# An eight-core graph block kernel: dummy products, separate adjacency loads, small steps on other engines, a new order

## The chip, the cores and the metric

The kernel runs on all 8 cores of one Trainium2 chip. Each core gets 16 of the 128 graphs and all weights; the cores exchange nothing. The metric is the device time of the slowest core in microseconds (us); the span is the time from a core's first instruction to its last. The engines are TensorE (PE), VectorE (DVE), ScalarE (ACT), GpSimd (POOL) and SyncE (SP, which here issues the transfers).

## The reference

For every graph, with nodes n = 128 and features F = 256, four blocks follow each other, each with a residual sum and a layer norm. All are kept in float32 accuracy.

```
x1 = LN(x + GCN(x, adj))           three layers: adj @ (x @ W) + b, relu after the first two
x2 = LN(x1' + HYP(x1'))            H = (adj != 0); K = H diag(1/edge size) H^T; D = 1/(H w), w = adj row 0
                                   h = relu(D K x1' W1^T + b1); h = LN(h); y = D K h W2^T + b2; y + x1' (x1' = x1)
x3 = LN(x2 + ATT(x2, adj))         p = softmax over nodes of sum_m adj * (q k^T)/8; p * v
y  = LN(x3 + relu(DIF(x3, adj)))   alpha = adj * exp(leaky(s_i + s_j)); three hops with alpha / row sum
```

The edge size is the number of nonzero entries of a column of adj. The steps of GCN are called ax, h1, s2, as2, s3 and gcn in the kernel, those of HYP k, kx, widen, turn_h, narrow and mix, those of ATT x2T, attend, ak, score and prob, those of DIF x3T, s_y2, s_row, y01, hop1 and hop2.

## The kernel before

**Tiling.** The 16 graphs of a core are worked on as 8 pairs (G = 2). A step is one function, called with the pair p; it works on both graphs at once ([128, 512] or so), or on one of them (`widen0`, `widen1`). Products whose operands were split run as three passes of `float32r` operands (hi x hi, lo x hi, hi x lo: L550 to L552), the others as plain float32 products, which stand in the trace as two instructions each. For a split ACT writes the `_hi` part (L811) and DVE or POOL subtracts it to get the `_lo` part (L1042 on DVE, L1285, L1310, L1323, L1328 on POOL).

**Order.** Each engine has a plan: a table step -> due times of the 8 pairs (`PE_PLAN`, `ACT_PLAN`, `DVE_PLAN`, `POOL_PLAN`, `SP_PLAN`). Only the order of the numbers counts: `in_order` sorts them, and the engine issues its steps in that order and no other. So a step whose operand is late holds up all that stand behind it on its engine. The stages of up to four pairs overlap on PE in this way.

**Banks.** PSUM has 8 banks. `take` gives every PE step the next bank in turn; it waits until the reader of the step that had this bank 8 turns before is done (table `read`). For ax that reader is `ax_lo` on DVE.

**Waits.** `after(engine, signal, p)` makes the engine wait until the step behind the signal is done for pair p. `loaded` counts the two transfers of a pair, adjT and x, together: whoever needs one waits for both.

**Steps that the text speaks of.**
- Before its first step PE multiplies the identity by itself (L796), WARM_UP times; each of these products is two instructions.
- `setup_b1`, `setup_bk`, `setup_b3_b2` spread bias rows over the partitions by products with a single row (or three) of ones. `setup_w2_sums` (PE), its copy on ACT, `setup_spread` on SP (a store and two broadcast loads) and `setup_w2c` on DVE (`w2_centre`, L1003 and L1004, four instructions of 128x256 with both tensors in SBUF) make the centred weights that narrow needs.
- `incidence` (DVE, L1078) makes H of a pair, `edge_sum` (L1082), `edge_floor` (L1086) and `edge_inv` (L1091) make 1/edge size, `weight` (L1097) copies w next to it, `inc_w` (POOL, L1317) multiplies; PE's k takes the result.
- Every layer norm (five of each pair: ln0, lnh, ln1, ln2, ln3) is stats (L1021) and moments (L1026) on DVE, then `variance` on DVE (L1031 adds eps, L1034 negates the mean), then `root` on POOL (L1334 the power -1/2, L1338 the shift), then the scaling on ACT (L851).
- `s_col` (DVE, L1201) adds a constant to a 128x2 column, which `edge` on ACT takes as bias (L948).
- SP issues the loads of pairs 0 to 3 and of the weights in a fixed order; then `SP_PLAN` orders loads 4 to 7, the spread and the stores. A load of pair p waits until x_in of pair p - 4 was read (L479 and L480).

Of the kernel before, what the change touches and what calls it, by code (L numbers as in the profile page):

```python
# [69 lines left out]
ACT_PLAN = {  # L70
    "setup_w1": 6.40,
    "ax_hi": (6.93, 12.26, 15.85, 23.05, 27.80, 38.23, 46.98, 57.47),
    "setup_b1": 7.43,
    "setup_b3_b2": 7.92,
    "adjT_hi": (8.42, 8.86, 27.41, 49.94, 58.99, 71.50, 83.13, 103.40),
    "setup_w2": 9.21,
    "h1": (10.25, 16.35, 24.46, 29.70, 38.72, 47.97, 55.14, 66.68),
    "setup_w3": 11.73,
    "setup_bk": 12.76,
    "s2": (14.45, 22.56, 29.20, 34.95, 47.47, 60.40, 71.84, 85.10),  # L80
    "k": (17.83, 19.93, 36.45, 54.83, 71.19, 82.82, 105.91, 113.00),
    "setup_w2_rows": 18.14,
    "h2": (18.45, 25.94, 33.47, 42.77, 52.86, 63.53, 79.80, 97.52),
    "setup_hyp_w1T": 20.24,
    "s3": (23.96, 31.69, 45.31, 50.39, 63.04, 78.28, 88.61, 116.63),
    "setup_w_qkv": 28.29,
    "norm0": (32.40, 44.24, 59.34, 61.97, 86.49, 102.33, 113.31, 131.50),
    "kx_hi": (35.96, 49.45, 65.51, 76.01, 93.59, 106.22, 116.14, 136.11),
# [21 lines left out]
DVE_PLAN = {  # L110
    "incidence": (5.43, 9.25, 14.15, 26.83, 35.69, 51.88, 73.70, 84.72),
    "setup_w1": 7.07,
    "ax_lo": (7.83, 12.90, 16.49, 23.69, 30.44, 39.37, 47.61, 58.69),
    "edge_sum": (8.43, 10.64, 17.09, 31.20, 38.04, 52.41, 82.96, 86.89),
    "edge_floor": (8.88, 12.62, 17.54, 36.84, 54.39, 64.75, 90.83, 95.71),
    "edge_inv": (9.09, 14.55, 27.24, 38.53, 59.37, 67.94, 91.04, 98.73),
    "weight": (9.17, 14.63, 27.92, 28.91, 38.37, 76.04, 103.46, 110.37),
    "setup_w2": 9.88,
    "h1_lo": (11.87, 18.36, 26.08, 31.53, None, None, None, None),
    "setup_vectors": 13.50,  # L120
    "setup_w3": 14.71,
    "deg_floor": (18.28, 28.08, 37.51, 55.93, 83.29, 83.61, 116.00, 116.08),
# [1303 lines left out]
```

## Time and profile before

| | |
|---|---|
| median of 3 runs | 240.04 us (239.77 to 240.5) |
| the profiled execution: time | 239.75 us |
| its span on the slowest core (core 1) | 238.0 us |
| spans of the 8 cores | 235.5 to 238.0 us |
| busy: PE / DVE / ACT / POOL | 220.6 / 176.0 / 143.7 / 114.1 us |
| PE's weight loads (PEld) | 202.5 us |

Times in the profile count from the span's start. A line number is that of the kernel's source. A timeline row gives start, length, engine, line, operation, output and inputs, the form, and how many instructions were merged; in brackets stands how long the engine had been idle and what ended it. A busy PE is not a PE at its peak, since matmuls are pipelined: the distance from one start to the next tells more than the length.

### The profile page before, as it was taken

Reading aid. Unit: us, or ns where it says so; the run is one execution under the profiler, and the core shown is the slowest. Engines: PE = TensorE matmul, PEld = TensorE weight load, DVE = VectorE, ACT = ScalarE, POOL = GpSimd, SP = SyncE. Lnnn points to the kernel's source line nnn. Section 1 sums busy time; section 2 is a strip of 40 time slices with the busy share of each in tenths; the row PEclk is TensorE's granted clock in tenths of the full one; section 3 lists DMA queues with packets and bytes.
Section 4 is the critical chain, followed back from the end, with each engine's and each line's share of the span. In section 5 each row is a group of like instructions: output and inputs, shape, how many; then the busy total and the mean of one; then the engine's idle time right before and its main releaser. Section 6 shows DMA issues by size and latency. Waiting matters only on the chain. (4 is left out here: it accounts for less than half of the span.)

```text
span 238.0 us, 4864 instructions; the slowest of 8 cores (235.5 to 238.0 us)
## 1 busy us (share of the span) xinstructions
PE 220.6 (93%) x1472; PEld 202.5 (85%) x1472; DVE 176.0 (74%) x592; ACT 143.7 (60%) x311; POOL 114.1 (48%) x153
## 2 busy tenths in 40 slices
PE   4979999995999999999999999999999999999850
PEld 3678999995999998999899999898999989888740
DVE  0145366839685788988888889987899867994883
ACT  2164788555568835657465727756465776787714
POOL 1015268549259263885555124437085343525542
PEclk9999999999799999999999999999999999999997
DMA  5992224201000000000000000000000100111013
GB/s 118 314 295 93 66 61 55 66 3 44 22 1 3 0 1 3 1 3 0 1 3 0 0 3 1 0 0 4 1 4 0 44 3 9 36 44 47 1 45 132
DMA packets 8441, 9.11 MB, mean 38 GB/s; under 512 B 856, under 2 KB 7263, under 8 KB 8416
## 3 DMA queue, kind: packets, MB, share of 16 engines
q1 hardware_dynamic: 8404, 8.80, 12.7%
q8 instruction: 12, 0.20, 0.4%
q14 instruction: 13, 0.11, 0.2%
q10 hardware_dynamic: 12, 0.01, 0.0%
HBM read 6.70 MB, written 2.10 MB: 37 GB/s over the span
## 5 line engine op out<-in xcount | busy, mean ns | idle before, releaser
L1334 POOL TENSOR_TENSOR ln_rstd<-ln_var_eps,neg_half 128x2 f32<-128x2 f32 x32 | 22.8, 712 | 36.3 <-DVE ln_var_eps L1031 35.9
L851 ACT ACTIVATE x<-x,ln_shift,ln_rstd 128x256 f32<-128x256 f32 x48 | 26.1, 593 | 7.7 <-POOL ln_shift L1338 7.5
L550 PE MATMUL bank<-w2c_hi,hT_hi 128*128 128x256 f32 x64 | 19.0, 297 | 0.0
L551 PE MATMUL bank<-w2c_lo,hT_hi 128*128 128x256 f32 x64 | 18.0, 281 | 0.0
L552 PE MATMUL bank<-w2c_hi,hT_lo 128*128 128x256 f32 x64 | 18.0, 281 | 0.0
L1021 DVE BATCH_NORM_STATS2 ln_stats<-x 128x6 f32<-128x256 f32 x48 | 17.7, 411 | 0.0
L1360 POOL TENSOR_TENSOR y<-y,bk_sum 128x512 f32<-128x512 f32 x8 | 10.3, 1285 | 14.3 <-ACT y L811 14.3
L1317 POOL TENSOR_TENSOR incT_w<-incT,edge_inv 128x256 f32<-128x256 f32 x8 | 5.8, 722 | 22.5 <-DVE edge_inv L1091 22.5
L1346 POOL TENSOR_TENSOR x<-x,b_b_rows 128x512 f32<-128x512 f32 x8 | 10.3, 1285 | 8.6 <-DVE x L1187 5.5
L1123 DVE SCALAR_TENSOR_TENSOR h_act<-bank,deg_inv,hyp_b_row 128x512 f32<-128x512 f32 x16 | 11.9, 743 | 3.2 <-issue 2.2
L550 PE MATMUL bank<-w_hop_hi,x3T_hi 128*128 128x512 f32 x32 | 14.0, 436 | 0.0
L550 PE MATMUL bank<-hyp_w1T_hi,kxT_hi 128*128 128x512 f32 x32 | 13.4, 417 | 0.0
L1042 DVE TENSOR_TENSOR axT_lo<-bank,axT_hi 128x512 fp32r<-128x512 f32 x8 | 5.5, 687 | 10.2 <-ACT axT_hi L811 10.2
L551 PE MATMUL bank<-w_hop_lo,x3T_hi 128*128 128x512 f32 x32 | 12.7, 395 | 0.0
L551 PE MATMUL bank<-hyp_w1T_lo,kxT_hi 128*128 128x512 f32 x32 | 12.6, 395 | 0.0
L552 PE MATMUL bank<-hyp_w1T_hi,kxT_lo 128*128 128x512 f32 x32 | 12.6, 395 | 0.0
L552 PE MATMUL bank<-w_hop_hi,x3T_lo 128*128 128x512 f32 x32 | 12.6, 395 | 0.0
L811 ACT ACTIVATE y<-bank 128x512 f32<-128x512 f32 x16 | 9.5, 591 | 5.0 <-PE bank L552 4.8
L905 ACT ACTIVATE h_act<-h_act 128x512 f32<-128x512 f32 x16 | 10.0, 624 | 3.9 <-DVE h_act L1123 3.9
L1334 POOL TENSOR_TENSOR lnh_rstd<-lnh_var_eps,neg_half 128x2 f32<-128x2 f32 x8 | 5.5, 693 | 13.9 <-DVE lnh_var_eps L1031 13.9
L550 PEld LDWEIGHTS bank<-w2c_hi,hT_hi 128*128 128x128 f32 x64 | 12.1, 189 | 0.1
L551 PEld LDWEIGHTS bank<-w2c_lo,hT_hi 128*128 128x128 f32 x64 | 12.1, 189 | 0.1
(181 smaller groups left out, 838.9 us busy)
## 6 DMA issues: line engine op xcount, KB each, us to landing
x_in<-in_x SPq DMA_DIRECT2D x8, 256.0 KB, 4.1
out<-y SPq DMA_DIRECT2D x8, 256.0 KB, 2.2
adjT<-in_adjT SPq DMA_DIRECT2D x8, 128.0 KB, 2.4
x<-in_w SPq DMA_DIRECT2D x3, 256.0 KB, 5.9
qkv<-in_w_hop SPq DMA_DIRECT2D x2, 384.0 KB, 9.5
h_act<-in_hyp_w1T SPq DMA_DIRECT2D x1, 512.0 KB, 8.9
y<-in_hyp_w2T SPq DMA_DIRECT2D x1, 512.0 KB, 9.9
w_qkv_raw<-in_w_qkv SPq DMA_DIRECT2D x1, 384.0 KB, 11.6
```

Of the source, the lines that this page charges most:

```text
L550: mm(dst, lhsT[0], rhs[0], start=start, stop=False)
L551: mm(dst, lhsT[0], rhs[1], start=False, stop=False)
L552: return mm(dst, lhsT[1], rhs[0], start=False, stop=stop)
L811: return nc.scalar.activation(dst, src, ACT.Copy)
L851: nc.scalar.activation(buf[p][:, g, :], buf[p][:, g, :], ACT.Identity, bias=shift[n][p][:, g:g + 1], scale=rstd[n][p][:, g:g + 1]).then_in ...
L905: nc.scalar.activation(h_act[p][:, g, :], h_act[p][:, g, :], ACT.Relu).then_inc(relu_sb.sem, 1)
L1021: v.bn_stats(stats[n][p][:, g, :], src).then_inc(stated[n].sem, 1)
L1123: v.scalar_tensor_tensor(h_act[p][:, g, :], bank_of(f"widen{g}", p)[:, 0:DH], deg_inv[p][:, g:g + 1], hyp_b1_row[:], ALU.mult, ALU.add).th ...
L1317: gp.tensor_tensor(incT_w[p][:, :, 0:N], incT[p][:], edge_inv[p][:].unsqueeze(2).broadcast_to([P, G, N]), ALU.mult).then_inc(inc_w_made.se ...
L1334: gp.tensor_tensor(rstd[n][p][:], var_eps[n][p][:], neg_half[:], ALU.pow).then_inc(rooted[n].sem, 1)
L1346: gp.tensor_tensor(x2[p][:], x1[p][:], both(hyp_b2_row), ALU.add).then_inc(xx_half.sem, 1)
L1360: gp.tensor_tensor(y[p][:], y01[p][:, :, 0:F], both(bk_sum[:]), ALU.add).then_inc(y0_made.sem, 1)
```

## The change

1. `WARM_UP` is 9 instead of 3, and `keep_busy` puts 8 more identity products between ax of pair 0 and h1 of pair 0. Their results are overwritten.
2. adjT is loaded and waited for by itself, x by itself; all eight adjT are issued early, those of pairs 4 to 7 behind the weights.
3. `incidence` adds the edge sizes up itself (`accum_out`); `edge_sum` and `edge_floor` go. The number TINY is added to each entry so that no size is zero.
4. `weight` moves from DVE to POOL, and so do the two instructions of `variance`, now at the head of `root`; `s_col` moves from DVE to ACT, at the head of `edge`.
5. All five plans are new. In the early part of PE the three bias products stand behind h1 of pair 0 instead of ahead of ax of pair 0, and k of pairs 0 and 1 come before ax of pair 1. SP does the spread before load 4.

The plans are cut to what the text speaks of:

```diff
-WARM_UP = 3
+WARM_UP = 9
+FILLS = {("ax", 0): 0, ("h1", 0): 8, ("s2", 0): 0}
...
 PE_PLAN = {
-    "setup_b1": 3.47,
-    "setup_bk": 4.33,
-    "setup_b3_b2": 4.77,
-    "ax": (5.63, 10.05, 11.29, 18.68, 24.62, 35.75, 39.43, 56.40),
-    "h1": (8.64, 14.24, 19.54, 26.19, 36.62, 45.37, 51.05, 64.08),
-    "k": (12.15, 18.24, 31.48, 49.04, 69.16, 78.07, 105.27, 112.35),
+    "ax": (5.14, 13.32, 19.16, 25.96, 36.99, 47.32, 59.74, 64.02),
+    "h1": (6.78, 16.89, 24.56, 34.02, 45.91, 51.85, 65.75, 73.96),
+    "setup_bk": 11.58,
+    "setup_b3_b2": 12.01,
+    "k": (12.88, 14.18, 28.40, 33.58, 60.61, 82.55, 112.41, 115.86),
+    "setup_b1": 14.62,
+    "s2": (15.48, 21.75, 29.91, 39.26, 53.26, 62.62, 79.74, 90.51),
...
 DVE_PLAN = {
+    "incidence": (4.09, 7.82, 13.52, 29.79, 40.70, 70.22, 72.84, 92.70),
+    "edge_inv": (8.10, 8.78, 15.64, 31.96, 54.44, 75.13, 96.61, 106.56),
+    "setup_w1": 8.18,
+    "ax_lo": (8.86, 15.72, 22.50, 30.82, 41.33, 50.40, 64.58, 71.38),
...
+    "moments_ln0": (29.59, 39.17, 54.52, 63.80, 79.06, 92.54, 115.40, 132.34),
+    "kx_lo": (39.37, 46.85, 69.62, 80.85, 91.35, 110.93, 127.68, 146.19),
+    "h_pre0": (42.27, 53.78, 76.97, 86.21, 94.82, 117.37, 131.03, 150.74),
+    "stats_h0": (44.34, 62.55, 81.44, 91.95, 101.31, 118.83, 140.13, 155.80),
-    "setup_w2c": 45.80,
+    "setup_w2c": 44.93,
...
 POOL_PLAN = {
+    "adjT_lo": (23.09, 26.33, 37.11, 52.38, 53.20, 75.62, 103.33, 117.40),
+    "x_b3": (24.99, 33.02, 37.93, 54.02, 66.88, 84.07, 104.14, 124.91),
+    "root0": (29.96, 39.54, 55.36, 73.94, 81.05, 94.64, 115.72, 137.80),
+    "xx": (34.36, 59.46, 64.13, 97.66, 122.10, 133.38, 149.70, 172.00),
-    "setup_w2c": 52.50,
+    "setup_w2c": 47.47,
+    "h1_lo": (None, None, None, None, 49.94, 57.30, 70.92, 82.72),
...
 SP_PLAN = {
-    "load": (0.00, 0.01, 0.02, 0.03, 17.82, 25.93, 33.77, 49.62),
-    "setup_spread": 26.93,
+    "load": (0.00, 0.01, 0.02, 22.74, 27.29, 34.40, 39.31, 55.40),
+    "setup_spread": 22.73,
...
-                sp.dma_start(adjTs[p][:], adjT_pairs[p]).then_inc(loaded.of(p), 16)
-                sp.dma_start(x_in[p][:], x_pairs[p]).then_inc(loaded.of(p), 16)
+                sp.dma_start(x_in[p][:], x_pairs[p]).then_inc(x_loaded.of(p), 16)
+
+            def load_adj(p):
+                sp.dma_start(adjTs[p][:], adjT_pairs[p]).then_inc(adj_loaded[p][0], 16)
...
+            for p in range(4, PAIRS):
+                load_adj(p)
...
+            def keep_busy(bank, step, p):
+
+                for _ in range(FILLS.get((step, p), 0)):
+                    mm(bank[:, 0:P], ident[:], ident[:], start=True, stop=True)
...
             def h1(p):
                 bank = take("h1", p)
+                keep_busy(bank, "h1", p)
                 pe.wait_ge(*lo_made["w1"])
                 after(pe, ax_lo, p)
...
             def edge(p):
 
+                act.wait_ge(wa_sb, 2)
+                after(act, s_y2_sb, p)
+                nc.scalar.activation(s_col[p][:], s_y2[p][:, :, 0], ACT.Identity, bias=s_const[:]).then_inc(s_col_made.sem, 1)
                 after(act, s_row_ps, p)
                 after(act, s_col_made, p)
...
             def incidence(p):
-                after(dve, loaded, p)
+
+                dve.wait_ge(*adj_loaded[p])
                 after(dve, k_ps, incT.before(p))
                 after(dve, inc_w_made, incT.before(p))
                 for g in range(G):
-                    v.tensor_scalar(incT[p][:, g, :], adjTs[p][:, g, :], 0.0, None, ALU.not_equal).then_inc(inc_made.sem, 1)
-
-            def edge_sum(p):
-                after(dve, inc_made, p)
-                v.tensor_reduce(edge_size[p][:], incT[p][:], AX.X, ALU.add).then_inc(size_sum.sem, 1)
...
+                    v.tensor_scalar(incT[p][:, g, :], adjTs[p][:, g, :], 0.0, TINY, ALU.not_equal, ALU.add,
+                                    accum_out=edge_size[p][:, g:g + 1]).then_inc(inc_made.sem, 1)
...
+            def weight(p):
+
+                pool.wait_ge(*adj_loaded[p])
+                after(pool, k_ps, incT_w.before(p))
+                gp.tensor_copy(incT_w[p][:, :, N], adjTs[p][:, :, 0]).then_inc(weight_set.sem, 1)
...
             def root(n, p):
 
+                after(pool, aggregated[n], p)
+                gp.tensor_scalar(var_eps[n][p][:], mean_var[n][p][:, :, 1], EPS, None, ALU.add).then_inc(averaged[n].sem, 1)
+                if n in SHIFTED:
+                    gp.tensor_scalar(neg_mean[n][p][:], mean_var[n][p][:, :, 0], -1.0, None, ALU.mult).then_inc(averaged[n].sem, 1)
                 after(pool, averaged[n], p)
                 after(pool, h_w2_made if n == "lnh" else normed[n], rstd[n].before(p))
                 gp.tensor_tensor(rstd[n][p][:], var_eps[n][p][:], neg_half[:], ALU.pow).then_inc(rooted[n].sem, 1)
```

## Rows read from the trace of the kernel before

**Rows 1.** Cores: span, mean granted clock of TensorE.

```profile
core 1: 238.0 us, clock 0.985
...
core 5: 235.5 us, clock 0.992
```

**Rows 2.** Windows, core 1: PE, PEld, DVE, ACT, POOL busy, clock, DMA share, GB/s.

```profile
57.00:60.00 3.00, 0.46 (x4) 0.46 (x4) 3.00 (x4) 1.06 (x3) 2.31 (x3) 1.00 0.45 125
60.00:64.00 4.00, 4.00 (x22) 3.86 (x21) 2.83 (x9) 2.13 (x4) 0.00 (x0) 0.57 0.01 5
...
80.00:220.00 140.00, 139.36 (x933) 128.76 (x933) 118.97 (x422) 87.79 (x195) 68.49 (x95) 1.00 0.03 9
```

**Rows 3.** Timeline of PE, first 27 us.

```profile
1.53 1.65 PE L796 MATMUL bank<-ident 128*128 128x128 f32 x6 [1.53 <-POOL ident L1274]
5.09 2.04 PE L583 MATMUL bank<-rows,ones 1*128 1x512 f32 x2 [1.92 <-DMA rows<-in_hyp_b]
...
9.62 2.08 PE L565 MATMUL bank<-adjT,x_in 128*128 128x128 f32 x8
13.20 0.55 PE L550 MATMUL bank<-axT_hi,w_hi 128*128 128x256 f32 x1 [1.50 <-DVE axT_lo L1042]
...
15.90 3.60 PE L565 MATMUL bank<-adjT,x_in 128*128 128x128 f32 x16
...
19.70 0.36 PE L550 MATMUL bank<-w_hi,h1T_hi 128*128 128x256 f32 x1
...
25.97 1.06 PE L565 MATMUL bank<-adjT,x_in 128*128 128x128 f32 x8
26.78 0.36 PE L550 MATMUL bank<-axT_hi,w_hi 128*128 128x256 f32 x1
```

**Rows 4.** Timeline of SP's queue and DVE in the same stretch.

```profile
3.17 0.43 SPq L481 DMA_DIRECT2D adjT<-in_adjT  x1
...
5.78 0.36 DVE L1078 TENSOR_SCALAR incT<-adjT 128x128 f32<-128x128 f32 x2 [5.78 <-DMA x_in<-in_x]
```

**Rows 5.** The instructions of line 481: issue to landing of adjT.

```profile
DMA to landing us min/median/max: 2.2/2.4/6.9
```

**Rows 6.** Timeline of POOL and DVE, 53 to 60 us.

```profile
53.05 1.29 POOL L1346 TENSOR_TENSOR x<-x,b_b_rows 128x512 f32<-128x512 f32 x1 [3.05 <-ACT x L851]
53.29 5.59 DVE L1004 SCALAR_TENSOR_TENSOR y<-y,vec_cols,w_mean 128x256 f32<-128x256 f32 x4
...
57.34 1.26 POOL L1323 TENSOR_TENSOR h1T_lo<-h1T_raw,h1T_hi 128x512 fp32r<-128x512 f32 x1 [0.15 <-ACT h1T_hi L811]
...
58.81 0.68 DVE L1042 TENSOR_TENSOR axT_lo<-bank,axT_hi 128x512 fp32r<-128x512 f32 x1
```

**Rows 7.** Waits between 50 and 62 us: total, times, longest.

```profile
PE bank L677 <- DVE axT_lo L1042: 2.6, 1, 2.6
```

**Rows 8.** Instructions of four lines: ns min/median/max, first and last start.

```profile
L1187 DVE SCALAR_TENSOR_TENSOR x<-qkv,prob,x x16: 446/476/485, 118.2 to 211.9; 128x256 f32<-128x256 f32 x16
...
L1201 DVE TENSOR_SCALAR s_col<-s_y,s_const x8: 209/461/1280, 149.2 to 222.6; 128x2 f32<-128x2 f32 x8
...
L1078 DVE TENSOR_SCALAR incT<-adjT x16: 201/219/1326, 5.8 to 99.6; 128x128 f32<-128x128 f32 x16
...
L1338 POOL TENSOR_TENSOR ln_shift<-ln_neg_mean,ln_rstd x32: 194/195/497, 39.4 to 234.5; 128x2 f32<-128x2 f32 x32
```

**Rows 9.** Timeline of DVE and POOL, 86 to 92 us.

```profile
86.37 2.02 DVE L1078 TENSOR_SCALAR incT<-adjT 128x128 f32<-128x128 f32 x2
87.02 1.30 POOL L1323 TENSOR_TENSOR h1T_lo<-h1T_raw,h1T_hi 128x512 fp32r<-128x512 f32 x1
```

**Rows 10.** Timeline of POOL, DVE and PE, 219 to 222 us.

```profile
219.41 1.28 POOL L1360 TENSOR_TENSOR y<-y,bk_sum 128x512 f32<-128x512 f32 x1 [2.27 <-ACT y L811]
219.44 1.28 DVE L1201 TENSOR_SCALAR s_col<-s_y,s_const 128x2 f32<-128x2 f32 x1
...
221.75 1.13 PE L782 MATMUL bank<-hop,alphaT 128*128 128x256 f32 x4 [0.79 <-DVE hop L1218]
```

More of the change, by code:

```diff
@@ L77 @@
[L77 to L87, printed above, removed]
@@ new lines @@
+    "k": (13.52, 19.97, 30.57, 40.46, 64.44, 86.40, 113.05, 119.18),
+    "setup_bk": 13.83,
+    "setup_b3_b2": 14.88,
+    "setup_hyp_w1T": 15.38,
+    "setup_w3": 16.29,
+    "setup_b1": 16.82,
+    "s2": (17.31, 25.26, 31.52, 42.30, 55.94, 67.93, 84.65, 92.98),
+    "h2": (20.28, 28.60, 33.79, 50.60, 65.95, 76.97, 93.48, 105.65),
+    "setup_w2_rows": 22.26,
+    "adjT_hi": (22.57, 25.76, 27.74, 37.60, 50.26, 68.42, 83.25, 111.87),
+    "s3": (24.76, 33.08, 39.47, 57.15, 72.44, 82.75, 101.17, 118.69),
@@ new lines @@
+    "norm0": (32.02, 41.23, 62.88, 75.90, 86.71, 99.57, 120.56, 139.77),
+    "kx_hi": (37.11, 45.00, 68.77, 79.95, 90.71, 109.63, 126.78, 145.56),
+    "relu0": (43.06, 55.40, 80.44, 87.77, 100.64, 118.15, 134.52, 151.76),
+    "relu1": (44.46, 60.30, 84.12, 94.96, 105.11, 122.59, 140.84, 159.66),
+    "setup_w2c": 46.38,
+    "hT_hi0": (47.29, 62.38, 83.63, 89.85, 108.55, 121.62, 139.28, 160.66),
+    "hT_hi1": (47.79, 67.43, 85.90, 98.58, 112.22, 125.05, 144.40, 163.33),
+    "setup_w_qkv": 56.43,
@@ L109 @@
+    "setup_hops": 72.93,
+    "setup_w_s": 74.69,
[4 rows of a table added]
+    "exp": (111.41, 123.52, 144.90, 160.19, 170.95, 181.79, 186.38, 198.23),
[4 rows of a table added]
+    "edge": (135.05, 157.63, 164.43, 182.26, 193.04, 202.89, 207.77, 211.52),
[3 rows of a table added]
 }
 DVE_PLAN = {
[L111 to L115, printed above, removed]
@@ new lines @@
+    "weight": (9.16, 9.42, 23.91, 31.64, 57.04, 80.79, 88.38, 106.31),
+    "setup_hyp_w1T": 16.47,
+    "adjT_lo": (23.09, 26.33, 37.11, 52.38, 53.20, 75.62, 103.33, 117.40),
[5 rows of a table added]
+    "root_h": (51.29, 69.56, 87.28, 102.23, 118.21, 127.85, 143.39, 163.99),
+    "h2_lo": (None, None, None, None, 68.22, 78.62, 96.31, 107.30),
+    "root1": (72.27, 92.96, 108.65, 110.32, 136.12, 144.94, 160.25, 178.81),
+    "setup_w_qkv": 85.41,
+    "setup_hops": 88.64,
+    "root2": (120.42, 140.29, 152.45, 167.45, 180.84, 190.10, 195.47, 203.21),
@@ L630, in ax @@
                 bank = take("ax", p)
-                after(pe, loaded, p)
+                keep_busy(bank, "ax", p)
+                pe.wait_ge(*adj_loaded[p])
+                after(pe, x_loaded, p)
                 nodes_mix(bank, x_in[p], adjTs[p]).then_inc(ax_ps.sem, 1)
@@ L645, in s2_ @@
                 bank = take("s2", p)
+                keep_busy(bank, "s2", p)
                 pe.wait_ge(*lo_made["w2"])
@@ L887, in adjT_hi_ @@
             def adjT_hi_(p):
-                after(act, loaded, p)
+                act.wait_ge(*adj_loaded[p])
                 after(act, gcn_ps, adjT_parts.before(p))
@@ L1023, in moments @@
             def moments(n, p):
+                after(dve, averaged[n], mean_var[n].before(p))
                 for g in range(G):
@@ L1026, in moments @@
                     v.bn_aggr(mean_var[n][p][:, g, :], stats[n][p][:, g, :]).then_inc(aggregated[n].sem, 1)
-            def variance(n, p):
-                after(dve, aggregated[n], p)
-                after(dve, rooted[n], var_eps[n].before(p))
-                v.tensor_scalar(var_eps[n][p][:], mean_var[n][p][:, :, 1], EPS, None, ALU.add).then_inc(averaged[n].sem, 1)
-                if n in SHIFTED:
-                    after(dve, shifted[n], neg_mean[n].before(p))
-                    v.tensor_scalar(neg_mean[n][p][:], mean_var[n][p][:, :, 0], -1.0, None, ALU.mult).then_inc(mean_turned[n].sem, 1)
             def measure_rows(n, p, rows):
@@ L1195, in x3T_lo_ @@
                 trailing(flat(x3T[p][1]), bank_of("x3T", p)[:], flat(x3T[p][0]), x3T_lo)
-            def s_col_(p):
-                dve.wait_ge(wa_sb, 2)
-                after(dve, s_y2_sb, p)
-                after(dve, edge_leaky, s_col.before(p))
-                v.tensor_scalar(s_col[p][:], s_y2[p][:, :, 0], s_const[:], None, ALU.add).then_inc(s_col_made.sem, 1)
             def sums(p):
@@ L1248, in _ @@
                 "ax_lo": ax_lo_, "h1_lo": h1_lo_, "h2_lo": h2_lo_, "s3_lo": s3_lo_, "r0": r0, "kx_lo": kx_lo_, "r1": r1,
-                "incidence": incidence, "edge_sum": edge_sum, "edge_floor": edge_floor_, "edge_inv": edge_inv_,
-                "weight": weight,
+                "incidence": incidence, "edge_inv": edge_inv_,
                 "deg_floor": deg_floor_, "deg_rec": deg_rec_, "degree": degree,
                 "x2T_lo": x2T_lo_, "scored": scored_, "max": max_, "prob_inv": prob_inv_,
-                "prob": prob_, "r2": r2, "x3T_lo": x3T_lo_, "s_col": s_col_, "sums": sums,
+                "prob": prob_, "r2": r2, "x3T_lo": x3T_lo_, "sums": sums,
                 "sums_inv": sums_inv_, "hop1": hop1_, "norm3": norm3,
@@ L1300, in x_b3 @@
             def x_b3(p):
-                after(pool, loaded, p)
+                after(pool, x_loaded, p)
                 pool.wait_ge(b3_b2_sb, 1)
@@ L1351, in alpha @@
                 after(pool, edge_exp, p)
-                after(pool, loaded, p)
+                pool.wait_ge(*adj_loaded[p])
                 after(pool, hop2_ps, alphaT.before(p))
@@ L1362, in _ @@
             steps = {
-                "setup_hops": hops_lo, "x_b3": x_b3, "adjT_lo": adjT_lo_, "inc_w": inc_w, "h1_lo": h1_lo_, "h2_lo": h2_lo_,
+                "setup_hops": hops_lo, "x_b3": x_b3, "adjT_lo": adjT_lo_, "weight": weight, "inc_w": inc_w, "h1_lo": h1_lo_, "h2_lo": h2_lo_,
                 "root0": lambda p: root("ln0", p), "root_h": lambda p: root("lnh", p), "root1": lambda p: root("ln1", p),
```

130 lines of the change are left out of this document (49 added, 81 removed), and 124 rows, old and new, of tables (ACT_PLAN, DVE_PLAN, PE_PLAN, POOL_PLAN).

## The prediction

> **What bounds the kernel now.** I read the table of cores first, then the busy time by stretches, then PE's timeline at the start and wherever a stretch shows it idle, then the waits and the other engines beside each hole. The spans run from 235.5 to 238.0 us; core 5, whose granted clock is higher than core 1's, has the shortest [rows 1]. PE sets the time: from 80 to 220 us it is busy 139.36 of 140, DVE 119, ACT 88, POOL 68 [rows 2]. So taking work off DVE is worth nothing by itself there. Worth something is what shortens the stretch before PE is saturated, what closes PE's holes, and the end behind its last product. There are three places.
>
> *The start.* PE runs six identity products (from 1.53), then three bias steps from 5.09 to 9.62, then ax of pair 0, though x of pair 0 was in when DVE began `incidence` at 5.78 [rows 3, 4]. All of this runs at the lower of PE's two levels, 1.2 GHz: sixteen instructions of 128x128 take 3.60 us at 15.90, eight of the same form 0.81 us at 25.97 to 26.78, where it is 2.4 GHz [rows 3]. The clock column does not show it here; the distances do. The first step at the higher level is s2 of pair 0, at 19.70.
>
> *The hole near 58 us.* PE works 0.46 of 3.00 us, and in the 4 us behind it the granted clock is 0.57 on average [rows 2]. PE waited 2.6 us for k of pair 3 on DVE's `ax_lo` [rows 7]: that is the bank, which ax of pair 6 still held, since k reads no axT. `ax_lo` ran at 58.81, right behind `w2_centre`, whose four instructions took 5.59 us from 53.29 [rows 6], 1.40 each; L1187, of the same operation and size, takes 0.48 at most [rows 8]. All that time POOL worked, from 53.05 to 58.60, with gaps of at most 0.2 us. I read it as one engine waiting for the other at SBUF. L1201 (209 to 1280 ns) and L1078 (201 to 1326 ns) show the same spread [rows 8], and each long one shown lies beside a long POOL instruction [rows 9, 10].
>
> The Trainium skill, SBUF — State Buffer, section "Who interferes with whom", names this: POOL and some forms of DVE instruction share a port pair that one holds for a whole instruction, and a tensor_scalar that also writes its accumulator is not such a form. By that rule the new `incidence` could not be held up.
>
> *The end.* At 219.44 `s_col` of pair 6 takes 1.28 us beside POOL's 1.28; hop1's sums stand behind it on DVE, and PE sits idle 0.79 us before hop2 of pair 5 [rows 10].
>
> **The change part by part.**
>
> **A, start.** What PE had done by 19.70 costs at the higher level: bias steps (9.62 - 5.09)/2 = 2.27; ax 0.81; h1 (15.90 - 13.20)/2 = 1.35; ax of pairs 1 and 2 and k 3.80/2 = 1.90; together 6.33 us [rows 3]. After: 18 warm-up instructions instead of 6, at 0.22 each (3.60/16), end near 5.5, before x has come, so they cost nothing. ax starts at 5.8 and takes 1.8, to 7.6. The 8 products (16 instructions) take 3.6, to 11.2. h1 needs axT, which came 3.58 us after ax started (13.20 - 9.62), so at 9.4: h1 begins at 11.2, behind the products. The rest, 6.33 - 0.81 = 5.5 us, ends at 16.7 at the higher level. The clock before rose some 6.5 us after PE had become busy without a break (13.20 to 19.70); from 5.8 that gives 12.3, so 1.1 us still run at the lower one and lose 0.55: 17.25. Gain 19.70 - 17.25 = 2.45, say 2.5. If the clock is up during the products already, h1 starts at 9.4 and all is done at 14.9: gain 4.8. If it isn't up before 19.7, as before, 8.5 us at half do 4.25, and the rest ends near 21.0: a loss of 1.3. I take the middle, since PE is busy without a gap from 5.8.
>
> What is queued there: `incidence` of pair 1 now stands ahead of w1's lo half and of `ax_lo` of pair 0 on DVE, and waits for adjT of pair 1, issued at 3.17 and landing 2.2 to 6.9 us later [rows 4, 5], at 10.1 at the latest. Behind it come two `incidence` (0.4), two small ones (0.3) and two of 0.68 [rows 4, 6], so `ax_lo` would end at 12.2 and h1 be 1.0 us late. Typically (2.4) it is no wait. On ACT the first large weight is now split ahead of w3 and s2's copy; it was issued early and I count no wait, at worst 1 us. The adjT of pairs 4 to 7 add their transfers behind the weights, where nobody waits for one. On SP the spread stands ahead of load 4: its wait for w2's rows holds back loads 4 to 7, none needed before 35 us. All this is in the bounds of A: -1.3 to 4.8.
>
> **B, the hole near 58.** `setup_w2c` stays on DVE, but POOL's order beside it differs. Between `x_b3` of pair 2 and the split of w2c, which needs its result, POOL has only `root` of ln0, pair 1, about 1.3 us. On DVE seven longer steps stand between the moments that this root waits for and `w2_centre`: kx_lo, s3_lo, incidence, ax_lo, h_pre twice and stats, some 4 us at about 0.7 or less each [rows 6, 8]. So POOL will have run dry, and the four take 4 x 0.48 = 1.9 us instead of 5.59. The bank comes free 3.7 us sooner, more than the 2.6 of the wait. With the hole goes the lower clock behind it: idle 3.00 - 0.46 = 2.54 and 4 x (1 - 0.57) = 1.7 [rows 2], together 4.3 us. What is late next there: nothing; PE finds its operands, as from 80 on. From below 0, where POOL is busy beside it after all; from above 4.3. I take 4.3.
>
> **C, small waits on DVE.** `s_col` leaves DVE: 0.8 us of PE's idle time [rows 10]. On ACT it is one more small ACTIVATE ahead of L948, 16 columns of output in all, hidden under PE; without cover 8 x about 0.3 = 2.4. The two `incidence` at 86.37 took 2.02 instead of 0.44 [rows 9]; all of PE's idle time from 80 to 220 is 0.64 [rows 2], so this is worth 0.3. The accumulator adds an instruction to each `incidence` and saves the reduction and the floor; either way it is DVE time under PE. C is 1.1 (0 to 1.4).
>
> **D, POOL's new instructions.** Per kernel 8 `weight` and 40 + 32 small ones ahead of the roots. The trace has no such form on POOL; nearest is L1338, 128x2 with two inputs, 0.195 us [rows 8]. 80 x 0.195 = 15.6 us on an engine with 114 of 238 busy: hidden. But each layer norm gets longer by two of them less the DVE pair (about 0.07 apart): 0.3 us, from 0.1 (overlapped) to 0.9 (L1338's longest, twice). In the middle the order around PE hides it; at the end ln3 of pair 7 lies on the path, once: +0.3.
>
> The Trainium skill, GPSIMD Engine Reference, section "Engine selection", speaks against this move: elementwise work belongs on VectorE, GpSimd being about half as fast with two inputs. By it one would expect a loss; its mechanism, worked out from rows, is the third rival.
>
> **E, new order.** The sums of PE's work don't change but for the 28 identity instructions more. Where other steps meet, new holes of some tenths arise; I add as much as PE idles from 80 to 220 now: 0.6. At worst one hole like B's, 4.3.
>
> **Sum.** 239.75 (the profiled execution; its span is 238.0 with 1.75 around it) - 2.5 - 4.3 - 1.1 + 0.3 + 0.6 = 232.75. The median of the runs, 240.04, is 0.3 higher; halfway between the two bases I say 232.9.
>
> **The rivals.**
> 1. *The hole stays* (0.13): POOL is busy when `w2_centre` runs, or another hole of that kind opens, and the clock falls behind it. For: the order is new everywhere, DVE and POOL still share SBUF. Against: the queues as read above. 232.9 + 4.3 = 237.2.
> 2. *The products don't lift the clock* (0.10): the start loses 1.3 instead of gaining 2.5: 236.7. For: six products and 4.5 us of bias steps with one row did not lift it. Against: those were one or three rows high and had gaps; the new stretch is dense. The change would then do half of what it does.
> 3. *POOL's longer norms come onto the path* (0.10, slower): 40 norms x 0.33 = 13.2 us if each one delays PE: 246.1. It decides from where more than 7.1/0.33 = 22 of 40 do so. For: POOL is the only way from moments to scaling, PE has no slack. Against: PE works on up to four pairs between, and idles 0.64 us in 140 [rows 2].
> 4. *1 and a weak 2 together* (0.04): within 0.3%, about 240.
>
> **How the numbers follow.** The forecast gets 0.63. Faster 0.63 + 0.13 + 0.10 = 0.86, same 0.04, slower 0.10, the bound being 0.3% (0.7 us), about what a measurement of this kernel can tell from no change. The range starts at 229.3 (A at 4.8, E at 0, D at 0, C at 1.4: 232.9 - 2.3 - 0.6 - 0.3 - 0.3 = 229.4) and reaches to the first rival, 237.3; with the third, the fourth and the tails of the others some 2 in 10 stay out.
>
> **What would show it.** Right: ax of pair 0 at about 5.8, h1 near 11, s2 of pair 0 at distances of 0.12 us; L1004 at about 0.5 us each, no hole of PE over 1 us between 20 and 215, a granted clock of 1 there; L1078 without values over 0.5 us; PE's first wait at hop2 of pair 5 gone; the stretch from the last moments to the last scaling longer by 0.3. Wrong: L1004 still over 1 us; starts 0.21 us apart in s2 of pair 0; ACT's waits on the shift (L1338) much longer and PE waiting behind them; a new hole on a bank whose reader stands behind a waiting instruction.

## The result and the profile after

The changed kernel took 238.76 us in the median of 21 runs (236.61 to 241.13), the kernel before 240.15 in the same jobs. The ratio is 0.9934, with a 95% interval of 0.9917 to 0.9952: 0.66% faster, which is more than the 0.3% that a measurement can tell. The forecast was 232.9, range 229.3 to 237.3. The time lies outside it: of the 7 us expected, 1.4 to 1.6 came. (The ratios, here and in the experiments, leave out runs in which one die was over 1% longer than the other at a lower clock or that were over 1.5% above the fastest, 10 of these 21, while medians and counts of clocks take in all runs.)

First the table of cores of the profiled execution (237.89 us): span and mean granted clock of TensorE.

```profile
core 0: 236.0 us, clock 0.958
core 1: 232.2 us, clock 0.981
...
core 3: 230.7 us, clock 0.988
...
core 6: 230.9 us, clock 0.989
core 7: 230.0 us, clock 0.988
```

The answer is in this table. Six cores lie between 230.0 and 230.9 us; the forecast with its 1.75 us around the span meant 231.15. Two are longer at a lower clock, and the metric takes the longest. In the trace of before, the clocks lay between 0.984 and 0.992. Over all 21 runs, 81 of 168 cores had a clock under 0.985, and their spans come in steps: 231.5 to 232.2 us at 0.981, 232.8 to 234.3 at 0.973, 235.3 to 235.7 at 0.966, 236.0 to 237.1 at 0.958, and 237.7 to 238.6 at 0.955. The other 87, called undisturbed below, lie between 229.2 and 231.0, in the median at 230.2. So the lower clock is no property of core 0; about every second core draws it, and with eight cores one nearly always draws a long one.

Where is it low? The windows of core 0, with the columns of [rows 2]:

```profile
8.00:11.00 3.00, 1.03 (x10) 0.87 (x9) 1.83 (x8) 0.78 (x2) 1.36 (x4) 1.00 1.02 321
11.00:15.00 4.00, 4.00 (x16) 3.49 (x17) 0.00 (x0) 1.47 (x3) 0.37 (x1) 0.56 0.99 298
15.00:18.00 3.00, 3.00 (x12) 2.25 (x12) 0.57 (x5) 0.65 (x2) 0.00 (x0) 0.50 0.98 302
18.00:22.00 4.00, 4.00 (x12) 2.27 (x12) 2.38 (x9) 2.64 (x6) 0.83 (x1) 0.50 0.76 235
22.00:26.00 4.00, 4.00 (x23) 4.00 (x24) 0.00 (x0) 1.12 (x2) 1.54 (x1) 0.61 0.18 53
57.00:60.00 3.00, 3.00 (x22) 2.73 (x22) 1.22 (x4) 2.91 (x8) 2.96 (x2) 1.00 0.00 0
60.00:64.00 4.00, 4.00 (x36) 4.00 (x36) 3.96 (x11) 2.20 (x6) 3.83 (x6) 1.00 0.01 2
80.00:215.00 135.00, 135.00 (x914) 125.40 (x913) 105.87 (x344) 88.58 (x203) 83.25 (x155) 1.00 0.03 9
```

The last three rows answer [rows 2]: the hole near 58 is gone, and so is the lower clock behind it. From 80 to 215 us PE has no idle time at all. The loss is in the first five stretches. PE works 1.03 of 3.00 us before 11, and from there to past 25 the clock is about half. The first three of these stretches on core 3:

```profile
8.00:11.00 3.00, 1.28 (x12) 1.09 (x10) 1.02 (x6) 1.24 (x3) 0.30 (x1) 1.00 0.96 303
11.00:15.00 4.00, 3.05 (x18) 2.51 (x18) 0.81 (x3) 1.26 (x3) 1.44 (x4) 1.00 0.96 321
15.00:18.00 3.00, 3.00 (x19) 2.15 (x18) 2.08 (x10) 2.21 (x6) 0.00 (x0) 1.00 0.98 307
```

Core 3 was idle too, yet kept its clock. PE's timeline of core 0 (start, duration, instruction, and in brackets the idle time before it and what ended it; answers to [rows 3]):

```profile
1.52 3.75 PE L807 MATMUL bank<-ident 128*128 128x128 f32 x18 [1.52 <-POOL ident L1261]
6.00 1.13 PE L572 MATMUL bank<-adjT,x_in 128*128 128x128 f32 x8 [0.73 <-DMA x_in<-in_x]
6.96 1.95 PE L551 MATMUL bank<-ident 128*128 128x128 f32 x16
10.89 0.35 PE L557 MATMUL bank<-axT_hi,w_hi 128*128 128x256 f32 x1 [1.97 <-DVE axT_lo L1049]
...
13.23 1.22 PE L610 MATMUL bank<-bk_rows,ones 3*128 3x256 f32 x2
14.25 1.91 PE L590 MATMUL bank<-rows,ones 1*128 1x256 f32 x4
...
21.82 0.58 PE L557 MATMUL bank<-w_hi,h1T_hi 128*128 128x256 f32 x1
```

And of core 3:

```profile
5.83 1.67 PE L572 MATMUL bank<-adjT,x_in 128*128 128x128 f32 x8
7.33 1.95 PE L551 MATMUL bank<-ident 128*128 128x128 f32 x16
...
11.95 0.36 PE L557 MATMUL bank<-axT_hi,w_hi 128*128 128x256 f32 x1 [2.67 <-DVE axT_lo L1049]
...
18.05 0.38 PE L557 MATMUL bank<-w_hi,h1T_hi 128*128 128x256 f32 x1
```

The sixteen identity instructions took 1.95 us on both, not the 3.60 that the forecast took from [rows 3]: the clock was already at the higher level. The records put the rise at 4.6 us on core 0 and between 5.0 and 7.6 on the others. Then h1 does not come. PE stands idle 1.97 us on core 0 and 2.67 on core 3, for `ax_lo`. The clock records of core 0 put the fall at 11.46, 0.57 us into h1, and the return at 25.11; on core 1, after 2.79 us of idle time, it falls at 11.83 and is back at 15.24. The other six waited 1.65 to 2.72 us and kept it. s2 of pair 0, at 19.70 before, starts at 18.05 on core 3 and at 21.82 on core 0. Why `ax_lo` is late stands in DVE's timeline of core 0:

```profile
8.91 0.29 DVE L1086 TENSOR_SCALAR_CACHE_REDUCE incT<-adjT 128x128 f32<-128x128 f32 x1 [5.48 <-DMA adjT<-in_adjT]
...
9.41 0.67 DVE L997 TENSOR_TENSOR w_lo<-x,w_hi 128x512 fp32r<-128x512 f32 x1
...
10.07 0.67 DVE L1049 TENSOR_TENSOR axT_lo<-bank,axT_hi 128x512 fp32r<-128x512 f32 x1
```

DVE stands 5.48 us at `incidence` of pair 1 until its adjT lands. The lo half of w1 and `ax_lo`, whose inputs are there by 8.15, queue behind it. The transfer, issued at 3.2, took 5.7 to 6.9 us, depending on the core.

### The profile page after: what moved, and what is told of

The parts are those of the page before. It is cut to its first block, busy times and chain, and to the rows that moved or that the text cites. A ratio compares the mean times of both kernels' runs of the same rounds, so it can differ in the third digit from the quotient of the medians.

```text
span 236.0 us, 4891 instructions; the slowest of 8 cores (230.0 to 236.0 us)
## 1 busy us (share of the span) xinstructions
PE 222.8 (94%) x1500; PEld 204.5 (87%) x1500; DVE 159.2 (67%) x504; ACT 145.0 (61%) x319; POOL 132.3 (56%) x233
## 4 chain that ended last, share of the span: by engine, by line
PE 90%; DMA 2%; POOL 2%; DVE 1%; issue 1%; SPq 1%; ACT 1%; POOLq 0%
PE bank L557 20%; PE bank L559 19%; PE bank L558 19%; PE bank L572 9%; PE bank L565 3%; PE bank L707 3%; PE bank L722 3%; PE bank L793 3%; DMA adjT<-in_adjT 2%; PE bank L787 2%; PE bank L688 2%; PE bank L590 2%; PE bank L740 1%; POOL ln_rstd L1331 1%; PE bank L619 1%
## 5 line engine op out<-in xcount | busy, mean ns | idle before, releaser
L1326 POOL TENSOR_SCALAR ln_var_eps<-ln_mean_var 128x2 f32<-128x2 f32 x32 | 7.5, 234 | 22.1 <-DVE ln_mean_var L1041 20.6
L1342 POOL TENSOR_TENSOR x<-x,b_b_rows 128x512 f32<-128x512 f32 x8 | 10.3, 1285 | 10.7 <-DVE x L1182 8.4
L822 ACT ACTIVATE qkv<-bank 128x384 f32<-128x384 f32 x16 | 7.5, 489 | 13.4 <-PE bank L559 12.7
L1049 DVE TENSOR_TENSOR hT_lo<-bank,hT_hi 128x512 fp32r<-128x512 f32 x16 | 10.9, 682 | 5.5 <-ACT hT_hi L822 5.5
L1086 DVE TENSOR_SCALAR_CACHE_REDUCE incT<-adjT 128x128 f32<-128x128 f32 x16 | 3.9, 278 | 15.1 <-DMA adjT<-in_adjT 8.4
L822 ACT ACTIVATE hT_hi<-bank 128x512 fp32r<-128x512 f32 x16 | 9.3, 590 | 5.7 <-PE bank L707 5.7
L1035 DVE BATCH_NORM_STATS2 lnh_stats<-h_act 128x6 f32<-128x512 f32 x16 | 10.9, 684 | 2.0 <-ACT h_act L916 2.0
L1350 POOL TENSOR_TENSOR alphaT<-e_exp,adjT 128x256 f32<-128x256 f32 x8 | 5.9, 733 | 11.3 <-ACT e_exp L965 11.3
```

What stands on the lines that cost most here:

```text
L822: return nc.scalar.activation(dst, src, ACT.Copy)
L1035: v.bn_stats(stats[n][p][:, g, :], src).then_inc(stated[n].sem, 1)
L1049: v.tensor_tensor(dst, src, hi.bitcast(F32), ALU.subtract).then_inc(done.sem, 1)
L1342: gp.tensor_tensor(x2[p][:], x1[p][:], both(hyp_b2_row), ALU.add).then_inc(xx_half.sem, 1)
```

## The experiments

Each was timed against the kernel before, on the same chip. "Fallen" counts the cores, over all runs of a kernel, with a granted clock under 0.985; it is used only for kernels in the new order, since in the old one the hole near 58 alone gives 0.984.

**1. `incidence` of pair 1 behind `ax_lo` of pair 0.** If the wait for adjT makes the gap, and the gap lets the clock fall, this takes both away.

```diff
-    "incidence": (4.09, 7.82, 13.52, ...
-    "edge_inv": (8.10, 8.78, 15.64, ...
+    "incidence": (4.09, 8.87, 13.52, ...
+    "edge_inv": (8.10, 8.88, 15.64, ...
```

> The changed kernel, with incidence and edge_inv of pair 1 put behind ax_lo of pair 0 on VectorE, nothing else. Theory (the clock falls because PE stands idle some 2 to 2.7 us between the dummy products and h1 of pair 0, which waits for axT_lo behind incidence of pair 1 and so behind the landing of adjT of pair 1): h1 of pair 0 starts at about 9.3 instead of 10.9 to 12.0, the idle time is under 0.5 us, no core shows a mean granted clock under 0.985, all cores lie at 228 to 230.5 us, the time is 230.5 to 232. Rival (the clock falls because the bias products that follow, of one and three rows, do not keep it up): about 4 of 10 cores still show 0.955 to 0.981, time 237 to 239.

231.54 us (231.14 to 231.94), ratio 0.9641 (0.9618 to 0.9665). None of 32 cores had fallen. PE at the start of core 1:

```profile
5.61 1.13 PE L572 MATMUL bank<-adjT,x_in 128*128 128x128 f32 x8
6.58 1.95 PE L551 MATMUL bank<-ident 128*128 128x128 f32 x16
8.84 0.36 PE L557 MATMUL bank<-axT_hi,w_hi 128*128 128x256 f32 x1 [0.32 <-DVE axT_lo L1049]
```

and its DVE:

```profile
8.01 0.68 DVE L1049 TENSOR_TENSOR axT_lo<-bank,axT_hi 128x512 fp32r<-128x512 f32 x1
9.62 0.28 DVE L1086 TENSOR_SCALAR_CACHE_REDUCE incT<-adjT 128x128 f32<-128x128 f32 x1 [0.92 <-DMA adjT<-in_adjT]
```

The wait for adjT is still there, but `ax_lo` no longer stands behind it. The gap of PE shrinks to 0.32 us (none to 0.70 on the eight cores). Two numbers moved in a plan win back 7.2 us: the position of `incidence` had eaten most of the change's gain. The bias steps stand where they stood, so they are not what takes the clock away in the changed kernel. On core 0 x came late (6.49 us) and the clock rose only at 10.92; h1 was at 11.3, and its span of 230.1 is the longest.

**2. 24 products instead of 8.** This fills the gap with work and leaves the wait in place, so it tells the gap from the wait.

```diff
-FILLS = {("ax", 0): 0, ("h1", 0): 8, ("s2", 0): 0}
+FILLS = {("ax", 0): 0, ("h1", 0): 24, ("s2", 0): 0}
```

> The changed kernel with 24 dummy products ahead of h1 of pair 0 instead of 8. At the higher level they take some 5.2 us, to about 12.3, past the moment at which axT_lo is ready. Theory of the idle time: clocks all at 0.985 or more, typical core 0.5 to 1 us longer than the 230.3 us of an undisturbed core now (h1 starts 0.3 to 1.5 us later), time 232 to 233. Rival (bias products): share of fallen cores as now, time 238 to 239.5.

234.34 us (233.53 to 237.0), ratio 0.9773 (0.9729 to 0.9817); none of 48 fallen. PE on core 1:

```profile
7.06 5.52 PE L551 MATMUL bank<-ident 128*128 128x128 f32 x48
12.34 0.36 PE L557 MATMUL bank<-axT_hi,w_hi 128*128 128x256 f32 x1
```

So a PE without a long gap ahead of h1 is enough to hold the clock, though `ax_lo` stands behind the wait as before. The price was more than expected: the median core of all six runs has 231.3 us, but where the clock rises late (at 10.5 us on core 2) the first of the 48 instructions run at the lower level and push h1 to as late as 14.7.

**3. `incidence` later and 16 products.**

```diff
-FILLS = {("ax", 0): 0, ("h1", 0): 8, ("s2", 0): 0}
+FILLS = {("ax", 0): 0, ("h1", 0): 16, ("s2", 0): 0}
```

(with the edit of experiment 1)

> The changed kernel with incidence and edge_inv of pair 1 behind ax_lo of pair 0, and 16 dummy products ahead of h1 instead of 8. PE's stream to h1 has no gap, but the products now end at about 10.9, 1.6 us behind the moment at which axT_lo is ready: clocks as with 8, every core 1.2 to 1.8 us longer than in the run with 8, time about 233. If there is still something to gain from a denser stretch: 231.5 or less.

233.57 us (232.57 to 235.97), ratio 0.9742 (0.9696 to 0.9788), none of 48 fallen. Beyond eight products, filling only costs: h1 starts at 9.9 to 10.9, in experiment 1 at 8.8 to 9.7 on seven cores (11.3 on core 0).

**4. `incidence` later and no products.** Does the early `ax_lo` suffice, or are the products needed too?

```diff
-FILLS = {("ax", 0): 0, ("h1", 0): 8, ("s2", 0): 0}
+FILLS = {("ax", 0): 0, ("h1", 0): 0, ("s2", 0): 0}
```

(with the edit of experiment 1)

> The changed kernel with incidence and edge_inv of pair 1 behind ax_lo of pair 0, warm-up of 9 products, none ahead of h1. PE idles about 1.5 us between ax and h1 of pair 0. If the gap ahead of h1 is what takes the clock away, and its length decides: fewer cores fall than in the changed kernel (81 of 168), time between 231.5 and 238. If the products ahead of h1 are needed to raise or hold the clock: many cores at the lower level until 15 to 27 us, 237 to 240. If they are not needed at all: 231 to 232, as with 8.

237.25 us (234.43 to 238.77), ratio 0.9827 (0.9777 to 0.9878); 26 of 48 fallen. PE on core 0:

```profile
8.18 0.54 PE L557 MATMUL bank<-axT_hi,w_hi 128*128 128x256 f32 x1 [1.95 <-DVE axT_lo L1049]
```

The early `ax_lo` alone leaves 1.5 to 2.9 us between ax and h1, and on five of the eight profiled cores the clock falls there. It came back after 3.4 us on these (spans 228.5 to 229.6); the longest, core 1 with 237.0, is one where it did not rise before 27.7. The length of the gap alone does not decide: core 4 waited 2.93 us and kept the clock, core 0 lost it after 1.95. With experiments 1 and 2 this shows that eight products need the early `ax_lo` and the early `ax_lo` needs the products, while 24 products hold the clock without it.

**5. No products and a short warm-up, in the new order.**

```diff
-WARM_UP = 9
-FILLS = {("ax", 0): 0, ("h1", 0): 8, ("s2", 0): 0}
+WARM_UP = 3
+FILLS = {("ax", 0): 0, ("h1", 0): 0, ("s2", 0): 0}
```

> The changed kernel with the old warm-up of 3 products and none ahead of h1; order and moved steps stay. If the dummy products are worth what the prediction gave them: every core runs at the lower level until 16 to 22 us, spans 233.5 to 236, time 235.5 to 238, with little spread between cores and runs. If the products are what costs (the other way to say that they lift the clock too early): time clearly under the 238.8 us of the changed kernel, 235 or less. If they do nothing: as the changed kernel.

239.99 us (238.56 to 240.74), ratio 0.9996 (0.9976 to 1.0015). Every theory had expected less. The cores, of which three rows:

```profile
core 0: 236.8 us, clock 0.987
core 1: 232.2 us, clock 0.988
...
core 7: 237.6 us, clock 0.988
```

The clock never falls here; it rises once, but at times from 14.6 to 27.05 us, depending on the core. s2 of pair 0 starts at 19.51 on core 1 and at 22.85 on core 0. PE waits 3.3 to 5.4 us for `ax_lo` ahead of h1 here, longer than in the changed kernel. With the lift left to chance the new order is worth nothing: what it gains near 58 is lost in the first 27 us.

**6. The same, with the bias steps later.** In the changed order three bias steps stand at 13 to 17 us; their products have one or three rows. Is it these that delay the rise?

```diff
-    "setup_bk": 11.58,
-    "setup_b3_b2": 12.01,
-    "setup_b1": 14.62,
+    "setup_bk": 17.00,
+    "setup_b3_b2": 17.10,
+    "setup_b1": 17.20,
```

(on PE, behind h1 of pair 1; on ACT 18.51 to 18.53; the rest as in experiment 5)

> The changed kernel without the new products (warm-up of 3, none ahead of h1) and with the three bias steps behind h1 of pair 1 on TensorE, their copies behind h1 of pair 1 on ScalarE. If the steps of one and three rows, which stand between h1 and s2 of pair 0, are what keeps the clock at the lower level up to 15 to 27 us: it now rises by 14 to 18 us on every core, s2 of pair 0 starts 2 to 5 us sooner, slowest core 233 to 235, time 235 to 237. If it is only the gaps and not what the steps are: as without the products, 239 to 240.5.

236.44 us (from 235.93), ratio 0.9845 (0.982 to 0.987). The clock now rises between 14.4 and 17.2 us, against 14.6 to 27.05, though PE still waits 3.3 to 5.2 us ahead of h1. On cores 0, 1 and 5 it then falls for 3.4 us near 23 to 24, right behind the moved steps, which run together for 2.4 us. The windows of core 1 from 14 to 26 us, columns as above:

```profile
14.00:18.00 4.00, 3.94 (x22) 3.75 (x22) 2.07 (x10) 2.46 (x6) 0.00 (x0) 1.00 0.98 271
18.00:22.00 4.00, 4.00 (x30) 3.71 (x30) 0.98 (x4) 2.93 (x6) 2.39 (x1) 1.00 0.89 297
22.00:26.00 4.00, 4.00 (x20) 3.18 (x18) 1.44 (x4) 3.48 (x8) 0.00 (x0) 0.73 0.23 72
```

PE is busy 4.00 of 4.00 in the last two, and the clock falls all the same. So it looks as if products of one or three rows, though they count as work in the profile, do little to lift the clock or to hold it. They don't always bring it down: cores 2 to 7 of the changed kernel kept theirs through the same steps, there split into 1.5 and 1.1 us with full-height products between. It may also be why core 0 of the changed kernel stayed at half until 25.11, for the bias steps came right behind the fall, but so they did on core 1, where it was back after 3.4 us; no run tried that by itself.

**7. In the kernel before: `setup_w2c` one place earlier on DVE.** Part B alone.

```diff
-    "setup_w2c": 45.80,
+    "setup_w2c": 44.37,
```

> The kernel before, with the one step setup_w2c on VectorE put one place earlier, ahead of h2_lo of pair 3 instead of behind h_pre1 of pair 0; there VectorE stands idle 4 us and GpSimd has a gap from 50.0 to 53.0. Theory (the hole of PE at 58 us and the lower clock behind it come from w2_centre lying beside GpSimd): L1004 falls from 1.4 us each to about 0.5 for most of the four, PE's hole at 57 to 60 goes, no core's clock falls at 58 to 61, time 235 to 236.5 (4.3 us less). Rival (the bank held by ax of pair 6 is late for another reason, or the hole moves): under 1.5 us gained, 238.5 or more.

235.30 us (235.22 to 236.03), ratio 0.9808 (0.9785 to 0.983): one number in a plan gives 4.6 us (4.1 to 5.2) of 240.04. Core 1, w2_centre:

```profile
L1004 DVE SCALAR_TENSOR_TENSOR y<-y,vec_cols,w_mean x4: 474/475/1493, 48.7 to 49.9; 128x256 f32<-128x256 f32 x4
```

and its windows:

```profile
57.00:60.00 3.00, 3.00 (x28) 3.00 (x27) 1.86 (x4) 2.75 (x7) 2.60 (x3) 1.00 0.29 74
60.00:64.00 4.00, 4.00 (x34) 3.91 (x33) 3.44 (x10) 3.91 (x10) 2.97 (x3) 1.00 0.12 43
```

Three of the four instructions take 0.475 us, beside POOL instructions of 128x2; the fourth, beside one of POOL's 128x512 subtractions (1.51 us), still 1.49. That is enough, the hole is gone, and with it the lower clock behind it.

**8. In the kernel before: 18 warm-up instructions and eight products ahead of h1.** The products without the rest.

```diff
-WARM_UP = 3
+WARM_UP = 9
...
+                for _ in range(8 if p == 0 else 0):
+                    mm(bank[:, 0:P], ident[:], ident[:], start=True, stop=True)
```

> The kernel before with the dummy products alone: warm-up of 9 products and 8 ahead of h1 of pair 0, old order, old steps. If the products by themselves are worth what term A gave them: the clock is up by 8 us, the bias steps and ax of pair 0 run at the higher level, h1 of pair 0 starts at 10 to 12, s2 of pair 0 at 15.5 to 17 instead of 18 to 19.7; the hole at 58 us stays; time 236.5 to 237.5. If the clock falls again on some cores, in the bias steps (one row high) or in the gap ahead of h1: some cores at 0.97 or less and a time within 1 us of 240.

239.44 us (238.84 to 240.19), ratio 0.9983 (0.9963 to 1.0002). In this order the bias steps stand first. On five of the eight profiled cores the clock rose at 4.5 to 6.1, fell at 7.9 to 9.5, during or right behind the bias steps and ax, and was back at 11.6 to 14.7; on the others it rose at 13.7 to 14.6. The hole near 58 stays on all. The median core is 1.6 us shorter than before (235.15 against 236.8), the slowest only 1.0, and the time spent outside the spans is 0.5 longer, so the metric shows no gain in this order, where the bias steps lie between the warm-up and the first dense steps.

**9. The moved steps alone, in the order of before.** The adjacency's own load, the accumulated edge sizes, `weight` and the roots' small steps on POOL, `s_col` on ACT; all plans, warm-up and products as before (some 35 rows of plan, not shown).

> The changed kernel's code (adjacency by itself, edge sizes accumulated, small steps on ScalarE and GpSimd) in the order of the kernel before, without the new dummy products. Term C (0.8 us at 219 us, 0.3 elsewhere) less term D (0.3): 0.5 to 1 us faster, 239.2 to 239.6, the hole at 58 us as before, since w2_centre still lies beside GpSimd. Rival 3 of the prediction (longer norms on GpSimd come onto the path): 241 or more. Rival: the moves are what closed the hole at 58, and the order had no part in it: 235 to 236.

240.04 us (from 239.9), ratio 1.0008 (0.9987 to 1.0028). Core 5, w2_centre:

```profile
L1018 DVE SCALAR_TENSOR_TENSOR y<-y,vec_cols,w_mean x4: 1340/1488/1515, 54.9 to 59.1; 128x256 f32<-128x256 f32 x4
```

and the wait behind it:

```profile
PE bank L688 <- DVE axT_lo L1049: 2.6, 1, 2.6
```

The wait of [rows 7] is back to the tenth. The moves by themselves give nothing that can be measured, and cost nothing: the third rival, POOL's longer norms, is refuted, since they are all in this kernel. And here `incidence` does run beside long POOL instructions, without being held up:

```profile
44.51 1.28 POOL L1344 TENSOR_TENSOR x<-x 128x512 f32<-128x512 f32 x1
44.60 0.28 DVE L1086 TENSOR_SCALAR_CACHE_REDUCE incT<-adjT 128x128 f32<-128x128 f32 x1
```

**10. `incidence` later and 24 warm-up instructions.** A try at a better version: PE busy until x arrives.

```diff
-WARM_UP = 9
+WARM_UP = 12
```

(with the edit of experiment 1)

> The changed kernel with incidence and edge_inv of pair 1 behind ax_lo of pair 0, 8 products ahead of h1, and a warm-up of 12 products instead of 9. In the run with 9 one core of eight got the higher level only at 10.9 us, because its warm-up had ended 0.8 us before x landed, and was 1.7 us longer than the others. With 12 the warm-up reaches 5.7 to 6.3 us: if that gap is what costs the slowest core, all cores lie at 227.5 to 229 us and the time is 230.5 to 231; if the longer warm-up only delays ax on cores whose x lands early, 231.5 to 232.5.

231.19 us (230.77 to 231.64), ratio 0.9637 (0.9613 to 0.9661); none of 40 fallen. The clock is up on all cores by 4.4 to 7.4 us, and their spans lie between 228.2 and 229.0. Against experiment 1 the intervals overlap, so it isn't shown to be faster, but no core is late any more. With 18 instructions the clock rose only at 10.3 to 10.9 us on three profiled cores of experiments 1 and 2, and these had waited 0.76 to 1.12 us between the warm-up and ax. It beats both kernels, the changed one by 7.6 us.

## Why the prediction was wrong, step by step

**A, start: the step that failed.** Right was: ax at 5.8 (5.52 to 6.24), the wait as a mechanism, `incidence` of pair 1 ahead of w1's lo half and `ax_lo`, and its price of "1.0 us late" at the worst. Wrong was "Typically (2.4) it is no wait". The 2.4 us of [rows 5] is the median over all eight pairs, and five of their transfers took 2.2 to 2.5; the three issued from 3.17 to 7.43, among the large weights, took 4.9 to 6.9. In the trace of before, pair 1's own took 4.7 to 5.3 us on the eight cores; on core 1:

```profile
DMA to landing us min/median/max: 4.9/4.9/4.9
```

In the changed kernel it took 5.7 to 6.9. h1 came at 10.9 to 12.1, as late as the bound had it, but on an idle PE.

The second error was larger. The forecast let the clock rise once, at 12.3 us, and then stay: "PE is busy without a gap from 5.8" was taken over from products at the lower level, and what a gap would do to the clock was not asked. It did not rise at 12.3 but at 4.6 to 7.6 us, within the warm-up of 18 instructions on cores 0 and 1 and within ax on the others; the products ran in 1.95 us instead of 3.6 and ended before h1's operand was there. An early lift followed by a gap gave what the forecast had no case for: the clock falls again, on the two profiled cores for 3.4 and 13.7 us, and going by the mean clocks on 81 of 168 cores. Experiments 1 and 2 each take the gap away by another way, and none of 80 cores falls.

The Trainium skill, TensorE: Matmul & The Clock Gate, section "HAM oscillation — how this bites in real kernels", describes this kind of loss: a wait between bursts of matmuls, there one of 3 to 5 us for a transfer, brings the clock back to half, and the next burst starts cold. The trace agrees only in part: cores 0 and 1 lost the clock behind shorter waits, 1.97 and 2.79 us, and the six others kept it through 1.65 to 2.72 us.

The bounds of A, -1.3 to 4.8, were too narrow below. That bound let the clock rise at 19.7 at the latest, "as before". Experiment 5 shows 14.6 to 27.05 in the new order, where the bias steps no longer lie in front of the dense work but in it; experiment 6 makes them the likely reason. And the work between h1 and s2 of pair 0, 5.5 us in the sum, took 6.10 on core 3 at the higher level (11.95 to 18.05). The gain of 4.8, "If the clock is up during the products already", was near when h1 also comes in time: the forecast's sum with it is 230.6, experiment 1 measured 231.54.

**The metric.** The forecast's sum was made for one core. On the undisturbed cores it was near: 230.2 against 231.15. But the slowest of eight decides, and an event that strikes a core every second time strikes one of eight nearly always. None of the 21 runs was free of it.

**B, the hole near 58: right.** The instructions of `w2_centre` and of `incidence` (min/median/max in ns), and POOL's next instruction behind its step at 50.31, on core 0 of the changed kernel:

```profile
L1018 DVE SCALAR_TENSOR_TENSOR y<-y,vec_cols,w_mean x4: 466/476/476, 53.9 to 55.1; 128x256 f32<-128x256 f32 x4
L1086 DVE TENSOR_SCALAR_CACHE_REDUCE incT<-adjT x16: 253/280/286, 2.9 to 102.2; 128x128 f32<-128x128 f32 x16
...
56.76 2.39 POOL L1272 TENSOR_TENSOR w2c_lo<-y,w2c_hi 128x1024 fp32r<-128x1024 f32 x1 [6.25 <-ACT w2c_hi L822]
```

0.476 us each, as forecast, against 1.40 before, and for the reason given: POOL had run dry and stood idle for 6.25 us around them. Experiment 7 prices the step alone at 4.6 us; forecast were 4.3. In the changed kernel it is hidden in the sum, since A gives it back.

**C, small waits: right in kind, too large in size.** `incidence` has no long value any more (286 ns at most, against 1326 in [rows 8]). The wait at hop2 of pair 5 [rows 10] is gone. But experiment 9, which holds C and D, gave 0.0 us, with an interval from -0.3 to +0.7, where 1.1 - 0.3 = 0.8 were forecast. In the order of before, at least, that is refuted; which of the two terms was off was not separated.

**D, POOL's small steps: right in kind, a little more in size.** The last norm on core 3:

```profile
225.87 0.22 POOL L1326 TENSOR_SCALAR ln_var_eps<-ln_mean_var 128x2 f32<-128x2 f32 x1
226.17 0.22 POOL L1328 TENSOR_SCALAR ln_neg_mean<-ln_mean_var 128x2 f32<-128x2 f32 x1
226.47 0.71 POOL L1331 TENSOR_TENSOR ln_rstd<-ln_var_eps,neg_half 128x2 f32<-128x2 f32 x1
227.25 0.19 POOL L1334 TENSOR_TENSOR ln_shift<-ln_neg_mean,ln_rstd 128x2 f32<-128x2 f32 x1
227.48 0.60 ACT L862 ACTIVATE y<-y,ln_shift,ln_rstd 128x256 f32<-128x256 f32 x1 [0.61 <-POOL ln_shift L1334]
```

From the end of the moments (225.78) to the scaling it is 1.70 us, before 1.28: 0.42 instead of 0.3, because each step takes 0.22 instead of 0.195 and the next starts 0.30 after it.

**E, new order: no new hole, and the 0.6 did not come.** On core 3 PE idles 0.42 us from 80 to 215, all of it one wait for `x3T_lo` at 212.91, and core 0 idles nowhere there; before it was 0.64 on core 1 [rows 2]. So the term came out as nothing or a small gain. No new hole over 1 us opened between 20 and 215 on cores 0, 1 and 3.

**The rivals.** The first (the hole stays), the third (POOL's norms) and the fourth (the first with a weak second) did not come, though the fourth was nearest in time (about 240). The second, "The products don't lift the clock" (236.7), looked at the right place but had the mechanism wrong: with the longer warm-up the clock was lifted, and eight products could not hold it.

## What to carry to other kernels

A lifted clock is to be kept as well as reached: after a warm-up look for the first gap of PE, and for who stands in front of the operand that ends it; a step that can wait for a transfer goes behind the steps whose inputs are there. Take a transfer's time from the row of that very transfer, not from a median over quieter ones. When the metric is the slowest of several cores, ask of each chance event how often one core meets it, and judge a version by its worst core.
